# Attention times values in one 129-column pass, its accumulators in two PSUM banks and the other items' ring in two instead of three

## The chip, the core and the metric

The kernel runs on one core of a Trainium2 chip. The metric is device time in microseconds (us) of one execution. A core has a matrix engine (TensorE, "PE" in the profile, with its weight loads shown apart as "PEld"), a vector engine (VectorE, "DVE"), an activation engine (ScalarE, "ACT"), a general engine (GpSimd, "POOL") and a queue engine (SyncE, "SP") that here only issues transfers. PE writes its results to PSUM, 8 banks of 512 fp32 columns on 128 partitions; DVE and ACT read them there, POOL reads only SBUF. Engines run on their own and meet through semaphores.

## The reference, cut to what matters

For a sequence of 2048 tokens of width 128 (layer-normed to `xn`) the reference computes 16-head attention (64 columns a head, rotary positions plus a Fourier term on q and k) and a gate from a mixture of 64 small experts, and returns `x + attention * silu(ffn)`:

```
q = q * cos + rotate_half(q) * sin + fenc
k = k * cos + rotate_half(k) * sin + fenc
dots = einsum('bhid,bhjd->bhij', q, k) * scale
attn = softmax(dots, axis=-1)
out = einsum('bhij,bhjd->bhid', attn, v)
```

The change touches the last line: the product of the probabilities with the values, its accumulation and its normalisation.

## The kernel before

The first 210 us or so hold the layer norm, the experts and the gate. The rest is attention, and all the change lies in it. The 16 heads are taken as 8 pairs (`PAIRS`), each pair as 8 units (`UNITS`: 2 heads times 4 blocks of 512 queries), each unit as 8 steps (`STEPS`) of two 128-key tiles, so 512 steps. Every engine runs its own function `unit` over the same units and steps, and the order of the instructions is what each engine's program says.

In a step PE does the following (its `unit`, lines 623 to 640). `scores` (576) makes the scores of step L+3 (`LEAD`) for two key tiles, each by two passes of 512 columns (591, 592), into one of the two halves of `ps_s`, which has 4 banks. `times_v` (596) is called 8 times, for two key tiles and four 128-query tiles. Each call makes three passes with fp16 operands: the high part of the probabilities `ph` is loaded as weights and multiplied with 65 columns (64 high parts of the values and a column of ones, which gives the row sums; 615), the same `ph` is loaded again and multiplied with the 64 low parts of the values (617), and the low part of the probabilities `pl` is loaded and multiplied with the 65 columns again (618). All add up in `ps_o[:, qt, 0:65]`, whose four query tiles share one PSUM bank. Between these come the "other items" (`aux`, 409) of the list `items` (80): every step has two `max` items, one 512-column pass each (427) whose maximum DVE takes in one reduction (915). Some steps have a third item: `proj` (q and k of 512 tokens of the next head, three 512-column passes; DVE follows with two instructions, 930 and 932), `v` (values of the next head, twelve 64-column passes; DVE 937 and 939), `turn_max` (431; DVE 922 and 924), `turn_o` (four transposes of the normalised output, 445; ACT copies them out, 778) and `out_proj` (450; DVE 942). For each head, `proj` items stand in its steps 0, 3, 7 and 9 and `v` items in steps 15, 17, 21 and 23.

The other items are numbered k in one order for all engines (`ORDER`, 107 to 129) and write to `ps_a`. From k = 4 on, `aux_bank` (287) gives item k bank k mod 3. Before its first pass PE waits (416) for the semaphore `aux_free`, which DVE raises when it has finished with an item; `aux_before` (291) says how many items must be done: k-2, so that item k-3, which had the same bank, is read. Where that item was a `turn_o`, PE waits for ACT's copy (418).

ACT exponentiates: line 750 takes 1024 score columns to `ph`; lines 758 and 761 keep an fp32 copy for the low parts, which POOL (1143) or DVE (1019) takes as the difference to `ph`. `shared` (60) says which of the two does a step's first half. In the last step of a unit ACT also copies `ps_o[:, :, 0:65]` to `o_raw` (`take_sums`, 770 to 773) between the instructions 750 and 758; only then may PE start the next unit's `times_v` (602). DVE then takes reciprocals (`take_rec`, 1024) and POOL multiplies `o_raw` by them into `o_sb` (`normalise`, 1145 to 1151), at step 2 of the next unit; for the second head of a pair, PE's `turn_o` waits for that at step 4 (443).

Of the kernel before, what the change touches and what calls it, by code (L numbers as in the profile page):

```python
# [7 lines left out]
F32 = mybir.dt.float32  # L8
# [3 lines left out]
ALU = mybir.AluOpType  # L12
ACT = mybir.ActivationFunctionType
# [3 lines left out]
P = 128  # L17
# [4 lines left out]
DH = 64  # L22
# [3 lines left out]
QT = QC // P  # L26
STEPS = N // (2 * P)
UNITS = 2 * NQ
# [15 lines left out]
SCALE = DH ** -0.5  # L44
VW = 2 * DH + 2
OW = DH + 1
DMA = 16
MOVES_MAX = 4
MOVES_REST = 6
# [16 lines left out]
def dve_tiles(L):  # L66

    return sum(shared(i) for i in range(L))
# [71 lines left out]
def program(nc, x, w_head, wqkv_all, wf, bf, four, cos, sin, w_out, b_out, rw, rb, w1, b1, w2, b2, sb2,  # L140
            expand, eye, out):
    ctx = ExitStack()
    with ctx:
        def sb(name, shape, dt, where=ctx):
            return where.enter_context(nc.sbuf_tensor(name, shape, dt))

        def sem(name):
            return ctx.enter_context(nc.semaphore(name))
# [72 lines left out]
        v_sb = [sb(f"v_{a}", [P, NT, VW], F16) for a in range(2)]  # L221
        wo_sb = sb("wo_sb", [P, D], F32)
        pf = sb("pf", [P, PF, QC], F32)
        ph = sb("ph", [P, 4, 2 * QC], F16)
# [1 line left out]
        max_p = sb("max_p", [P, 2, QT, KC], F32)  # L226
        max_n = sb("max_n", [P, 2, P], F32)
        max_r = sb("max_r", [QT, 2, 2, P], F16)
        o_raw = sb("o_raw", [P, 2, QT, OW], F32)
        o_rec = sb("o_rec", [P, 2, QT], F32)  # L230
        o_sb = sb("o_sb", [P, NT, 2 * DH], F32)
        ot_sb = sb("ot_sb", [P, QC], F32)
# [4 lines left out]
        with ExitStack() as over:  # L237
            ps_y = over.enter_context(nc.psum_tensor("ps_y", [P, N], F32))
            ps_h = over.enter_context(nc.psum_tensor("ps_h", [P, 2, 2, 512], F32))
        ps_a = ctx.enter_context(nc.psum_tensor("ps_a", [P, 3, 512], F32))  # L240
        ps_o = ctx.enter_context(nc.psum_tensor("ps_o", [P, QT, P], F32))

        ps_s = ctx.enter_context(nc.psum_tensor("ps_s", [P, 2, 2, 512], F32))

# [22 lines left out]
        aux_ready, aux_free, ot_copied = sem("aux_ready"), sem("aux_free"), sem("ot_copied")  # L267
# [6 lines left out]
        exp_high, exp_dve, exp_pool = sem("exp_high"), sem("exp_dve"), sem("exp_pool")  # L274
        pl_dve, pl_pool = sem("pl_dve"), sem("pl_pool")
        pv_done, acc_copied = sem("pv_done"), sem("acc_copied")
        rec_ready, o_ready = sem("rec_ready"), sem("o_ready")
        const_ready, fin, stored = sem("const_ready"), sem("fin"), sem("stored")

        SMALL = 5  # L280
        out_v = out[0].rearrange("(t p) d -> p t d", p=P)

        def ring(k):

            return k % 3

        def aux_bank(k):

            return ps_a[:, ring(k) if k >= 4 else k % 2, :]

        def aux_before(k):

            if k < 7:
                return k - 1 if k < 4 else k
            return k - 2

        block = ctx.enter_context(nc.Block())

# [102 lines left out]
        def _(pe):  # L401
            mm = nc.tensor.matmul
# [65 lines left out]
            for i in range(NT):  # L468
                if i % 4 == 0:
                    pe.wait_ge(x_split, i // 4 + 1)  # L470
                dst = ps_h[:, i // 8, 1, (i % 8) * E:(i % 8 + 1) * E]
                t = slice(i * P, (i + 1) * P)
# [123 lines left out]
            def times_v(L, n, g):  # L596

                U = L // STEPS
                a = (U // NQ) % 2
                if n == 0:  # L600
                    if L % STEPS == 0 and not (isinstance(g, int) and U + UNITS * g == 0):
                        pe.wait_ge(acc_copied, U + UNITS * g)
                    if isinstance(g, int) and g == 0 and L == 0:
                        pe.wait_ge(aux_free, len(PRE))
                    if shared(L):
                        pe.wait_ge(pl_dve, dve_tiles(L + 1) + PAIR_DVE * g)
                    else:
                        pe.wait_ge(pl_pool, pool_tiles(L + 1) - 1 + PAIR_POOL * g)
                if n == QT:
                    pe.wait_ge(pl_pool, pool_tiles(L + 1) + PAIR_POOL * g)  # L610
                i, qt = n // QT, n % QT
                kt = 2 * (L % STEPS) + i
                dst = ps_o[:, qt, :]
                c = slice(i * QC + qt * P, i * QC + (qt + 1) * P)
                mm(dst[:, 0:OW], ph[:, L % 4, c], v_sb[a][:, kt, 0:OW], start=(kt == 0 and qt == 0), stop=False,  # L615
                   skip_group_check=True)
                mm(dst[:, 0:DH], ph[:, L % 4, c], v_sb[a][:, kt, VW - DH:VW], start=False, stop=False, skip_group_check=True)  # L617
                last = mm(dst[:, 0:OW], pl[:, L % 4, c], v_sb[a][:, kt, 0:OW], start=False, stop=(kt == NT - 1),  # L618
                          skip_group_check=True)
                if n == 2 * QT - 1:  # L620
                    last.then_inc(pv_done, 1)
# [20 lines left out]
            for k in range(4, len(PRE)):  # L642
# [3 lines left out]
                if k in (FIRST, FIRST + 3, FIRST + 6):  # L646
                    L = (k - FIRST) // 3
                    scores(L, 1, 0)
                    scores(L, 0, 0)
            k = len(PRE)  # L650
            k = unit(0, 0, k, False)
            for g in range(PAIRS - 1):
                for U in range(1, UNITS + 1):
                    k = unit(U, g, k, False)
            for U in range(1, UNITS):
                k = unit(U, PAIRS - 1, k, True)
# [6 lines left out]
        def _(act):  # L663
# [8 lines left out]
            for c in range(4):  # L672
                act.wait_ge(xt_ready, c + 1)
                t = slice(c * 512, (c + 1) * 512)
# [95 lines left out]
            def take_sums(U, g):  # L770

                act.wait_ge(pv_done, STEPS * U + PAIR_STEPS * g)
                nc.scalar.activation(o_raw[:, (U - 1) % 2, :, :], ps_o[:, :, 0:OW], ACT.Copy).then_inc(acc_copied, 1)  # L773

            def copy_turned(k):

# [26 lines left out]
            k = len(PRE)  # L803
            k = unit(0, 0, k, False)
            for g in range(PAIRS - 1):
                for U in range(1, UNITS + 1):
                    k = unit(U, g, k, False)
            for U in range(1, UNITS):
                k = unit(U, PAIRS - 1, k, True)
# [4 lines left out]
        def _(dve):  # L814
            V = nc.vector
# [38 lines left out]
            for c in range(4):  # L854
                t = slice(c * 512, (c + 1) * 512)
# [36 lines left out]
            for c in range(4):  # L892
                dve.wait_ge(cw_turned, c + 1)
                t = slice(c * 512, (c + 1) * 512)
# [12 lines left out]
            def aux(it, k, g, hn, first, vpar):  # L907
                kind = it[0]
                src = aux_bank(k)
                if kind == "turn_o":  # L910
                    return
                dve.wait_ge(aux_ready, k + 1)
                if kind == "max":
                    _, U, qt, kc = it
                    V.tensor_reduce(max_p[:, U % 2, qt, kc:kc + 1], src, AX.X, ALU.max).then_inc(aux_free, 1)  # L915
                elif kind == "turn_max":
                    U = it[1]
                    if not (isinstance(g, int) and U + UNITS * g < 2):

                        dve.wait_ge(max_rows, 2 * DMA * (U - 1) + 2 * DMA * UNITS * g)  # L920
                    src = src[0:QT, 0:P]
                    V.tensor_scalar(max_r[:, U % 2, 0, :], src, 1 / MAX_UNIT, None, ALU.mult).then_inc(max_high, 1)
                    dve.wait_ge(max_high, U + 1 + UNITS * g)
                    V.scalar_tensor_tensor(out=max_r[:, U % 2, 1, :], in0=src, scalar=1 / MAX_UNIT, in1=max_r[:, U % 2, 0, :],
                                           op0=ALU.mult, op1=ALU.subtract).then_inc(aux_free, 1)
                elif kind == "proj":
                    c = it[1]
                    if not (first and c < 2):
                        dve.wait_ge(lo_done, 4 * hn + (c - 1))
                    V.scalar_tensor_tensor(out=turn1[:, c % 2, :], in0=src, scalar=rope_scale[:, 0:1],  # L930
                                           in1=cos_sb[:, c * 512:(c + 1) * 512], op0=ALU.mult, op1=ALU.mult)
                    V.scalar_tensor_tensor(out=turn2[:, c % 2, :], in0=src, scalar=rope_scale[:, 0:1],  # L932
                                           in1=sin_sb[:, c * 512:(c + 1) * 512], op0=ALU.mult, op1=ALU.mult).then_inc(aux_free, 1)
                elif kind == "v":
                    src = src[:, 0:VT * DH].rearrange("p (t d) -> p t d", t=VT)
                    t = slice(VT * it[1], VT * it[1] + VT)
                    V.tensor_copy(v_sb[vpar][:, t, 0:DH], src).then_inc(v_high, 1)
                    dve.wait_ge(v_high, NV * hn + (it[1] + 1))
                    V.tensor_tensor(v_sb[vpar][:, t, VW - DH:VW], src, v_sb[vpar][:, t, 0:DH], ALU.subtract).then_inc(aux_free, 1)
                elif kind == "out_proj":  # L940
                    t = slice(QT * it[1], QT * it[1] + QT)
                    V.tensor_tensor(s_acc[:, t, :], src.rearrange("p (t d) -> p t d", t=QT), s_acc[:, t, :], ALU.add)\
                        .then_inc(aux_free, 1)
# [126 lines left out]
            k = len(PRE)  # L1070
            k = unit(0, 0, k, False)
            for g in range(PAIRS - 1):
                for U in range(1, UNITS + 1):
                    k = unit(U, g, k, False)
            for U in range(1, UNITS):
                k = unit(U, PAIRS - 1, k, True)
# [9 lines left out]
        def _(pool):  # L1086
            G = nc.gpsimd
# [57 lines left out]
            def normalise(U, g):  # L1145

                pool.wait_ge(rec_ready, U + UNITS * g)
                qc, a = (U - 1) % NQ, ((U - 1) // NQ) % 2
                G.tensor_tensor(o_sb[:, QT * qc:QT * qc + QT, a * DH:(a + 1) * DH],
                                o_raw[:, (U - 1) % 2, :, 0:DH],  # L1150
                                o_rec[:, (U - 1) % 2, :].unsqueeze(2).to_broadcast([P, QT, DH]), ALU.mult).then_inc(o_ready, 1)

            def unit(U, g, k, last):
# [21 lines left out]
            k = len(PRE)  # L1175
# [3 lines left out]
            k = unit(0, 0, k, False)  # L1179
            for g in range(PAIRS - 1):  # L1180
                for U in range(1, UNITS + 1):
                    k = unit(U, g, k, False)
            for U in range(1, UNITS):
                k = unit(U, PAIRS - 1, k, True)
# [56 lines left out]
```

## Time and profile before

| | us |
|---|---|
| median of 3 runs | 1429.09 (1427.25 to 1429.38) |
| the profiled execution | 1427.99 |
| its span, first to last instruction | 1426.1 |
| PE, PEld busy | 1364.4, 904.3 |
| DVE, ACT, POOL busy | 1243.3, 1168.0, 1116.3 |

A line of a view by groups gives line, engine, operation, what is written from what, shape and count, then busy time in us and the mean of one instruction in ns. A line of the timeline gives start and length in us, engine, line and operation; where there is a bracket it tells the idle time before and what ended it. The ends of PE's passes are modelled (a pass stands there longer than the distance to the next one), so PE's pace is read from the starts.

### The profile page before, as it was taken

The numbers are of one execution on the slowest core, as the hardware profiler recorded it, in microseconds if no ns is written. First come the engines' busy times: TensorE is split into PE (matmuls) and PEld (weight loads), VectorE is DVE, ScalarE is ACT, GpSimd is POOL, SyncE is SP. The second block draws the span as 40 slices with busy tenths as digits, with TensorE's granted clock in tenths as the row PEclk, the third lists the DMA queues.
The fourth block names the chain that finished last, engine by engine and source line by source line (L and its number), as shares of the span: only waits on it lengthen the run. The fifth ranks groups of instructions, "written<-read, shape, count | busy, mean of one in ns | idle before, by whom it ended". The sixth has DMA issues, their size and how long they took to land.

```text
span 1426.1 us, 42154 instructions
## 1 busy us (share of the span) xinstructions
PE 1364.4 (96%) x17520; PEld 904.3 (63%) x17520; DVE 1243.3 (87%) x2262; ACT 1168.0 (82%) x1846; POOL 1116.3 (78%) x993
## 2 busy tenths in 40 slices
PE   7879968999999999999999999999999999999997
PEld 5657843666666666666666666666666666666665
DVE  6857878989898989898989899988999899989894
ACT  4623414999899898999899989989999899999986
POOL 2657762979788978888798879887979797979866
PEclk7989976999999999999999999999999999999999
DMA  7000020303020302121121202020302030303101
GB/s 252 3 0 1 12 60 14 73 10 72 5 64 16 67 14 54 29 49 31 31 51 30 51 21 62 21 60 17 66 17 64 9 74 9 71 6 66 39 2 31
DMA packets 45903, 57.94 MB, mean 41 GB/s; under 512 B 10960, under 2 KB 30064, under 8 KB 44912
## 3 DMA queue, kind: packets, MB, share of 16 engines
q1 hardware_dynamic: 45712, 55.25, 16.4%
q8 instruction: 138, 2.26, 0.7%
q14 instruction: 53, 0.43, 0.1%
HBM read 12.09 MB, written 1.05 MB: 9 GB/s over the span
## 4 chain that ended last, share of the span: by engine, by line
PE 71%; DVE 12%; ACT 9%; issue 5%; DMA 1%; SPq 1%; POOL 1%; POOLq 0%; DVEq 0%
PE ps_s L591 12%; PE ps_a L427 12%; PE ps_s L592 12%; PE ps_o L618 7%; PE ps_o L617 7%; PE ps_o L615 6%; DVE max_p L915 4%; ACT ph L750 3%; ACT ps_s L761 3%; PE ps_a L450 2%; ACT pf L758 2%; DVE turn L932 1%; DVE pl L1019 1%; DVE turn L930 1%; PE ps_a L431 1%
## 5 line engine op out<-in xcount | busy, mean ns | idle before, releaser
L1143 POOL TENSOR_TENSOR pl<-pf,ph 128x512 f16<-128x512 f32 x640 | 732.6, 1162 | 193.6 <-ACT pf L758 191.2
L915 DVE TENSOR_REDUCE max_p<-ps_a 128x1 f32<-128x512 f32 x1024 | 687.6, 683 | 82.8 <-PE ps_a L427 71.5
L750 ACT ACTIVATE ph<-ps_s 128x1024 f16<-128x1024 f32 x512 | 529.9, 1035 | 99.7 <-PE ps_s L592 96.0
L617 PE MATMUL ps_o<-v,ph 128*128 128x64 f16 x4096 | 448.5, 193 | 0.0
L615 PE MATMUL ps_o<-v,ph 128*128 128x65 f16 x4096 | 447.9, 192 | 0.2 <-ACT o_raw L773 0.2
L618 PE MATMUL ps_o<-v,pl 128*128 128x65 f16 x4096 | 446.9, 192 | 0.0
L615 PEld LDWEIGHTS ps_o<-v,ph 128*128 128x128 f16 x4096 | 380.2, 96 | 66.5 <-ACT o_raw L773 0.6
L617 PEld LDWEIGHTS ps_o<-v,ph 128*128 128x128 f16 x4096 | 375.9, 96 | 69.7
L427 PE MATMUL ps_a<-km,qm 128*128 128x512 f16 x1024 | 392.8, 385 | 3.8 <-DMA km<-qk_hi 3.8
L591 PE MATMUL ps_s<-qm,km 128*128 128x512 f16 x1024 | 388.6, 379 | 7.9 <-DVE pl L1019 5.4
L592 PE MATMUL ps_s<-qm,km 66*128 66x512 f16 x1024 | 390.3, 381 | 0.0
L618 PEld LDWEIGHTS ps_o<-v,pl 128*128 128x128 f16 x4096 | 377.2, 98 | 0.0
L758 ACT ACTIVATE pf<-ps_s 128x512 f32<-128x512 f32 x640 | 373.7, 610 | 0.0
L1019 DVE TENSOR_TENSOR pl<-ps_s,ph 128x512 f16<-128x512 f32 x384 | 261.3, 680 | 20.9 <-ACT ps_s L761 18.6
L761 ACT ACTIVATE ps_s<-ps_s 128x512 f32<-128x512 f32 x384 | 238.6, 621 | 0.0
L427 PEld LDWEIGHTS ps_a<-km,qm 128*128 128x128 f16 x1024 | 101.1, 99 | 138.6 <-DVE max_p L915 15.9
L591 PEld LDWEIGHTS ps_s<-qm,km 128*128 128x128 f16 x1024 | 99.4, 97 | 91.5 <-DVE pl L1019 37.0
L1093 POOL TENSOR_TENSOR hid_lo<-hid,hid_hi 128x512 fp32r<-128x512 f32 x80 | 107.8, 1356 | 51.2 <-DVE hid_hi L962 36.8
L592 PEld LDWEIGHTS ps_s<-qm,km 66*128 66x128 f16 x1024 | 99.0, 97 | 53.0 <-issue 1.1
L701 ACT ACTIVATE hid<-ps_h,b_sb 128x512 f32<-128x512 f32 x80 | 54.8, 688 | 80.2 <-PE ps_h L407 72.6
L1130 POOL TENSOR_TENSOR swapped<-swapped,fenc 128x512 f32<-128x512 f32 x60 | 76.2, 1270 | 5.3 <-DMA swapped<-turn 5.0
L1132 POOL TENSOR_TENSOR turn<-turn,swapped 128x512 f32<-128x512 f32 x60 | 76.2, 1270 | 4.7
(152 smaller groups left out, 1472.7 us busy)
## 6 DMA issues: line engine op xcount, KB each, us to landing
swapped<-turn SPq DMA_DIRECT2D x256, 64.0 KB, 2.1
qm<-qk_hi SPq DMA_DIRECT2D x30, 128.0 KB, 2.4
km<-qk_hi SPq DMA_DIRECT2D x30, 128.0 KB, 2.4
qm<-qk_hi SPq DMA_DIRECT2D x60, 64.0 KB, 2.0
km<-qk_hi SPq DMA_DIRECT2D x60, 64.0 KB, 2.0
w_sb<-w SPq DMA_DIRECT2D x2, 1280.0 KB, 7.2
qm<-max_r SPq DMA_DIRECT2D x128, 1.0 KB
qm<-qk_lo SPq DMA_DIRECT2D x15, 128.0 KB, 2.4
```

The source lines that it names most:

```text
L427: last = mm(dst, qm1[a][:, q0:q0 + P], km1[a][:, kc * 512:(kc + 1) * 512], start=True, stop=True)
L591: mm(dst, km1[a][:, kt], qm1[a][:, q], start=True, stop=False)
L592: last = mm(dst, km2[a][0:DH + 2, kt], qm2[a][0:DH + 2, q], start=False, stop=True)
L615: mm(dst[:, 0:OW], ph[:, L % 4, c], v_sb[a][:, kt, 0:OW], start=(kt == 0 and qt == 0), stop=False, skip_group_check=True)
L617: mm(dst[:, 0:DH], ph[:, L % 4, c], v_sb[a][:, kt, VW - DH:VW], start=False, stop=False, skip_group_check=True)
L618: last = mm(dst[:, 0:OW], pl[:, L % 4, c], v_sb[a][:, kt, 0:OW], start=False, stop=(kt == NT - 1), skip_group_check=True)
L750: nc.scalar.activation(ph[:, L % 4, :].rearrange("p (i q) -> p i q", i=2), ps_s[:, L % 2, :, :], ACT.Exp, scale=SCALE)\
L758: nc.scalar.activation(pf[:, n % PF, :], ps_s[:, L % 2, i, :], ACT.Exp, scale=SCALE).then_inc(exp_pool, 1)
L761: nc.scalar.activation(ps_s[:, L % 2, 0, :], ps_s[:, L % 2, 0, :], ACT.Exp, scale=SCALE).then_inc(exp_dve, 1)
L915: V.tensor_reduce(max_p[:, U % 2, qt, kc:kc + 1], src, AX.X, ALU.max).then_inc(aux_free, 1)
L1019: V.tensor_tensor(pl[:, L % 4, 0:QC], ps_s[:, L % 2, 0, :], ph[:, L % 4, 0:QC], ALU.subtract).then_inc(pl_dve, 1)
L1143: G.tensor_tensor(pl[:, L % 4, c], pf[:, n % PF, :], ph[:, L % 4, c], ALU.subtract).then_inc(pl_pool, 1)
```

## The change

The low parts of the values move to the columns right behind the ones, so that high values, ones and low values are 129 neighbouring columns, and `ph` is loaded once and multiplied with all 129. Low-value products get columns of their own in the accumulator (65 to 128) and are added to the others later, by POOL. An accumulator of a query tile is now 256 columns apart from the next, so `ps_o` has two banks; `ps_a` gives one up, and the other items turn in two: item k waits for item k-2.

```diff
+VO = OW + DH
...
-        o_raw = sb("o_raw", [P, 2, QT, OW], F32)
+        o_raw = sb("o_raw", [P, 2, QT, VO], F32)
...
-        ps_a = ctx.enter_context(nc.psum_tensor("ps_a", [P, 3, 512], F32))
-        ps_o = ctx.enter_context(nc.psum_tensor("ps_o", [P, QT, P], F32))
+        ps_a = ctx.enter_context(nc.psum_tensor("ps_a", [P, 2, 512], F32))
+        ps_o = ctx.enter_context(nc.psum_tensor("ps_o", [P, QT, 2 * P], F32))
...
-        def ring(k):
-            return k % 3
         def aux_bank(k):
-            return ps_a[:, ring(k) if k >= 4 else k % 2, :]
+            return ps_a[:, k % 2, :]
         def aux_before(k):
-            if k < 7:
-                return k - 1 if k < 4 else k
-            return k - 2
+            return k - 1
...
-                mm(dst[:, 0:OW], ph[:, L % 4, c], v_sb[a][:, kt, 0:OW], start=(kt == 0 and qt == 0), stop=False,
+                mm(dst[:, 0:VO], ph[:, L % 4, c], v_sb[a][:, kt, 0:VO], start=(kt == 0 and qt % 2 == 0), stop=False,
                    skip_group_check=True)
-                mm(dst[:, 0:DH], ph[:, L % 4, c], v_sb[a][:, kt, VW - DH:VW], start=False, stop=False, skip_group_check=True)
                 last = mm(dst[:, 0:OW], pl[:, L % 4, c], v_sb[a][:, kt, 0:OW], start=False, stop=(kt == NT - 1),
...
-                nc.scalar.activation(o_raw[:, (U - 1) % 2, :, :], ps_o[:, :, 0:OW], ACT.Copy).then_inc(acc_copied, 1)
+                nc.scalar.activation(o_raw[:, (U - 1) % 2, :, :], ps_o[:, :, 0:VO], ACT.Copy).then_inc(acc_copied, 1)
...
-                    V.tensor_tensor(v_sb[vpar][:, t, VW - DH:VW], src, v_sb[vpar][:, t, 0:DH], ALU.subtract).then_inc(aux_free, 1)
+                    V.tensor_tensor(v_sb[vpar][:, t, OW:VO], src, v_sb[vpar][:, t, 0:DH], ALU.subtract).then_inc(aux_free, 1)
...
                 pool.wait_ge(rec_ready, U + UNITS * g)
+                both = o_raw[:, (U - 1) % 2, :, 0:DH]
+                G.tensor_tensor(both, both, o_raw[:, (U - 1) % 2, :, OW:VO], ALU.add).then_inc(o_added, 1)
+                pool.wait_ge(o_added, U + UNITS * g)
                 G.tensor_tensor(o_sb[:, QT * qc:QT * qc + QT, a * DH:(a + 1) * DH],
-                                o_raw[:, (U - 1) % 2, :, 0:DH],
+                                both,
```

## Rows read from the trace of the kernel before

**Rows 1.** The page: busy time of each engine, and the chain that ended last.

```profile
PE 1364.4 (96%) x17520; PEld 904.3 (63%) x17520; DVE 1243.3 (87%) x2262; ACT 1168.0 (82%) x1846; POOL 1116.3 (78%) x993
...
PE 71%; DVE 12%; ACT 9%; issue 5%; DMA 1%; SPq 1%; POOL 1%; POOLq 0%; DVEq 0%
```

**Rows 2.** Busy time of each engine and granted clock in one pair of heads.

```profile
746.39:894.74 148.35, 147.50 (x2106) 96.35 (x2105) 135.57 (x246) 135.47 (x217) 125.38 (x115) 1.00 0.18 39
```

**Rows 3.** Groups of instructions by line, shapes apart.

```profile
L615 PE MATMUL ps_o<-v,ph 128*128 128x65 f16 x4096 | 447.9, 192 | 0.2 <-ACT o_raw L773 0.2
...
L615 PEld LDWEIGHTS ps_o<-v,ph 128*128 128x128 f16 x4096 | 380.2, 96 | 66.5 <-ACT o_raw L773 0.6
...
L758 ACT ACTIVATE pf<-ps_s 128x512 f32<-128x512 f32 x640 | 373.7, 610 | 0.0
...
L1149 POOL TENSOR_TENSOR o_sb<-o_raw,o_rec 128x256 f32<-128x256 f32 x64 | 39.8, 622 | 1.6 <-DVE o_rec L1024 1.6
...
L773 ACT ACTIVATE o_raw<-ps_o 128x260 f32<-128x260 f32 x64 | 25.3, 396 | 16.6 <-PE ps_o L618 16.6
```

**Rows 4.** Timeline of PE: one step's times_v, first and next, then a v item likewise.

```profile
606.18 0.19 PE L615 MATMUL ps_o<-v,ph 128*128 128x65 f16 x1
...
606.90 0.38 PE L591 MATMUL ps_s<-qm,km 128*128 128x512 f16 x1
...
644.90 0.19 PE L405 MATMUL ps_a<-w_hi,xh 128*128 128x64 f16 x1
...
645.25 0.19 PE L615 MATMUL ps_o<-v,ph 128*128 128x65 f16 x1
```

**Rows 5.** Timeline of DVE in the first half of one head.

```profile
617.99 0.73 DVE L932 SCALAR_TENSOR_TENSOR turn<-ps_a,rope_scale,sin_sb 128x512 f32<-128x512 f32 x1
...
626.70 0.74 DVE L932 SCALAR_TENSOR_TENSOR turn<-ps_a,rope_scale,sin_sb 128x512 f32<-128x512 f32 x1
...
634.00 0.68 DVE L915 TENSOR_REDUCE max_p<-ps_a 128x1 f32<-128x512 f32 x1
```

**Rows 6.** Timeline of PE in the same head, single passes.

```profile
618.02 0.38 PE L427 MATMUL ps_a<-km,qm 128*128 128x512 f16 x1
...
619.40 0.38 PE L427 MATMUL ps_a<-km,qm 128*128 128x512 f16 x1
619.97 0.39 PE L591 MATMUL ps_s<-qm,km 128*128 128x512 f16 x1 [0.19 <-DVE pl L1019]
...
627.14 0.38 PE L427 MATMUL ps_a<-km,qm 128*128 128x512 f16 x1
627.36 0.19 PE L615 MATMUL ps_o<-v,ph 128*128 128x65 f16 x1
...
633.95 0.38 PE L427 MATMUL ps_a<-km,qm 128*128 128x512 f16 x1
...
634.38 0.38 PE L592 MATMUL ps_s<-qm,km 66*128 66x512 f16 x1
634.74 0.39 PE L427 MATMUL ps_a<-km,qm 128*128 128x512 f16 x1
...
637.46 0.63 PE L445 MATMUL ps_a<-eye_sb,o_sb 128*128 128x128 f32 x4
...
639.38 0.38 PE L427 MATMUL ps_a<-km,qm 128*128 128x512 f16 x1
...
676.74 0.38 PE L427 MATMUL ps_a<-km,qm 128*128 128x512 f16 x1
```

**Rows 7.** Timeline of ACT: one copy of the sums, two copies of transposes.

```profile
626.26 0.39 ACT L773 ACTIVATE o_raw<-ps_o 128x260 f32<-128x260 f32 x1 [0.56 <-PE ps_o L618]
...
639.12 0.61 ACT L778 ACTIVATE ot_sb<-ps_a 128x512 f32<-128x512 f32 x1
...
676.93 0.61 ACT L778 ACTIVATE ot_sb<-ps_a 128x512 f32<-128x512 f32 x1
```

**Rows 8.** Timeline of POOL: one normalisation.

```profile
635.42 0.61 POOL L1149 TENSOR_TENSOR o_sb<-o_raw,o_rec 128x256 f32<-128x256 f32 x1
```

More of the change, by code:

```diff
@@ L276, in program @@
         pv_done, acc_copied = sem("pv_done"), sem("acc_copied")
-        rec_ready, o_ready = sem("rec_ready"), sem("o_ready")
+        rec_ready, o_added, o_ready = sem("rec_ready"), sem("o_added"), sem("o_ready")
         const_ready, fin, stored = sem("const_ready"), sem("fin"), sem("stored")
```

## The prediction

> **What bounds the kernel now.** I read the page first: PE is busy 96% of the span and holds 71% of the chain that ended last; no other engine holds more than 12% [rows 1]. Then one pair of heads in the view of stretches: 148.35 us, of which PE is busy 147.50, DVE 135.57, ACT 135.47 and POOL 125.38, at a granted clock of 1.00, the 2.4 GHz level [rows 2]. So in the attention part, some 85% of the time, PE's own work sets the pace, and any time in which PE waits that it did not wait before is added to the end, while time taken off PE's passes comes off the end, except where DVE is behind and PE would only reach its next wait sooner.
>
> Then the timeline, to get PE's real pace: a 65-column pass stands there with 192 ns [rows 3], but the next starts much sooner. In one step the 24 passes of the product with the values run from 606.18 to 606.90 [rows 4]: 0.72 us, 30.0 ns a pass, 90.0 ns a triple. 65 columns at 2.4 GHz are 27.1 ns, so each pass has about 2.9 ns beside its columns. The twelve 64-column passes of a v item run from 644.90 to 645.25 [rows 4]: 29.2 ns, of which 26.7 are columns and 2.5 the rest. The passes are paid by the column.
>
> **What the merged pass saves.** The columns stay the same (65 + 64 + 65 against 129 + 65); what goes is one pass's fixed part and one weight load. 129 columns are 53.75 ns; with a fixed part of 2.5 to 2.9 ns the merged pass takes 56.3 to 56.7, with the 30.0 of the other 86.3 to 86.7, so 3.3 to 3.7 ns a triple. No row shows an fp16 pass of 129 columns. At the best end both fixed parts vanish (80.8 ns, 9.2 saved); at the worst the pass takes as long as the 96 ns record of its weight load [rows 3] (126 ns, 36 lost). I take 3.3, since both rows nearest in kind give it: 4096 triples [rows 3] make **13.5 us saved**, 1.7 us in each pair.
>
> The record of a weight load is three times as long as the distance between passes, and 63% PEld busy [rows 1] stands beside 96% PE, so loads are hidden behind passes here. The Trainium skill, "TensorE: Matmul & The Clock Gate", section "Back-to-back issue gap", says otherwise of streams in which every pass has its own load: some 81 ns a pass at 128 columns and 131 at 512. By it the merged pass would lose about 21 ns a triple, an estimate of 86 us in all; the trace does not agree with it at the other widths, where 65 columns take 30.0 ns.
>
> **What two banks cost.** Here I went item by item. An item's passes may now start only when the item two before it has been read, not three. Where the trace already has such a wait for a bank, the pass starts 0.06 us after DVE ends: the reduction that began at 634.00 ends at 634.68 [rows 5], the pass that needs its bank starts at 634.74 [rows 6]. So I set, for every item of a pair, the end of the reader of the item two before, plus 0.06, against the start of the item's first pass. Most have room: with DVE not behind, an item is read well before the next user of its bank comes, about a step later. There is no room in two kinds of place.
>
> First, behind a `proj`. DVE spends two instructions on it and still owes the reductions around it and its own low part. The max that comes two items after the second `proj` of this head starts at 618.02, while DVE is done with that `proj` at 617.99 + 0.73 = 618.72 [rows 5, 6]: PE would wait 0.76 us. Part is not new: at 619.97 PE waits anyway, 0.35 us beyond the 0.22 that the pass at 619.40 needs [rows 6], for a low part of DVE, which does not come later through PE's wait. That leaves 0.41. Behind the third, DVE is done at 627.44 [rows 5] and the max is due at 627.14 [rows 6]: 0.36. Behind the fourth, a whole train is late: the max at 633.95 needs the bank of the reduction that ends at 634.68 [rows 5, 6], 0.79 late, of which the present wait at 634.74 (0.36 after the pass at 634.38, which needs 0.22) [rows 6] takes 0.14 back: 0.65. Between the trains DVE has caught up and waits for PE, so they add: 1.4 us in this head. The second head of the pair, walked the same way, comes to a little less; I take 1.3. Projections run within 15 heads: **19.5 us**.
>
> Second, behind a `turn_o`, whose reader is ACT, in the order of its exponentials. One copy ends at 639.73 [rows 7], the second item after it is due at 639.38 [rows 6]: 0.41 late. Another ends at 677.54 [rows 7], due 676.74 [rows 6]: 0.86. These are two of the four of a pair; the third, read the same way, gives a quarter of a us and the fourth falls into a train: 1.5 us, and with the last pair, where PE no longer sets the end, counted half, 7.5 pairs: **11.3 us**. The v and `turn_max` items come to some hundredths each and are left out.
>
> While DVE is behind, a faster PE gains nothing: about 609 to 620 and 627 to 637 in this head, 21 of 74 us, so 28% of the 13.5 us, **3.8 us, are not received**.
>
> **The rest.** ACT's copy of the sums goes from 260 columns (396 ns) to 516, about the 610 ns of 512 columns [rows 3]: 0.21 us more. The copy at 626.26 ends at 626.65 [rows 7] and the pass that waits for it starts at 627.36 [rows 6], behind four score passes and two max items: 0.71 us of room, of which 0.06 go to the signal, so the 0.21 lie beside PE's work. Without that cover they would cost 64 times 0.21, 13 us. Queued behind the copy on ACT are the exponentials for POOL and DVE, and ACT has 13 us idle in a pair [rows 2]. POOL's added sum is one more instruction on the same 256 columns, about 622 ns [rows 3], and a wait for itself of about 0.06: 0.7 us. Behind it stand POOL's low parts, with 23 us idle in a pair [rows 2], and PE's `turn_o`: the normalisation ends at 636.03 [rows 8], the transposes start at 637.46 [rows 6], 1.4 us of room. Hidden too, but at the end, where the last unit's sums go through ACT, DVE, POOL and PE with nothing beside, copy and sum count in full (0.9 us), and POOL's sum for the unit before stands among low parts that PE then waits for (0.6): **1.5 us**. DVE's write of the low values starts at an odd column now; it is 64 instructions of the kind shown, taken at no change, between none and 64 times 0.1 us. The transfers, and so SP's queue, are the same.
>
> **Sum.** -13.5 + 3.8 + 19.5 + 11.3 + 1.5 = +22.6 us on the profiled execution's 1428.0 (span 1426.1; the median of the runs is 1.1 above): **1450.6 us**. The ends of this case: the waits a quarter smaller, 3.7 ns saved and none lost behind DVE gives +9, 1437; the waits half larger, because a PE held up delivers the next item late and lets DVE starve in turn, gives about +38, 1466.
>
> **Rivals.** *Faster: the fixed part goes entirely.* With a wider pass covering the next weight load, a triple could fall to the bare 80.8 ns: 37.7 us saved, against 30.8 of waits and 1.5 at the end, nothing lost behind DVE: 1423.6. It decides from 7.9 ns a triple (32.3 us over 4096) on. For it: each pass has a few ns beside its columns. Against: 64-column and 65-column passes, of different operands, keep 2.5 to 2.9 ns [rows 4]. *No change: half the waits are taken up*, by present waits that go or by items that come to PE's queue in another rhythm: 15.4 + 1.5 - 13.5 = +3, 1431, and with 3.7 ns about 1429. Against: PE has hardly any waits to give back, it is idle 0.85 us a pair [rows 2], and the waits that follow the late items are already taken off. *Much slower: the wide pass is not hidden behind its load.* At the 96 ns record [rows 3] it loses 36 ns a triple, 147 us, and with the waits about 1590; the price by the skill's page stands above. Against: passes of 65 columns do not pay that record now. *The change does not do what it says:* the instructions are plain in the diff, so only the size is open.
>
> **How the numbers follow.** What a measurement of this kernel can tell from no change is about 0.2%, 2.9 us. My case, waits over saving, has 0.78 with the part above 1466 in it; the wide pass that pays its load 0.02; together 0.80 for slower. No change 0.07, faster 0.13. The range from 1426 to 1470 leaves out the faster rival and the far end of the slower ones; the likeliest case's own ends are 1437 and 1466.
>
> **What would show each step.** In the timeline the merged pass should be followed after 56 to 57 ns and the other after 30. A pair of heads should take 151 us instead of 148.35. In the waits, PE's passes and loads of line 427 should wait for DVE's maxima and second `proj` instruction, and for ACT's copy of the transposes, several times as long as now; DVE should wait for PE longer. ACT's copy near 610 ns, two POOL instructions of about 620 ns a unit, neither with PE waiting. Wrong, if a triple falls below 82 ns, or if the items behind `proj` and `turn_o` start without delay.

## The result and the profile after

The changed kernel takes 1473.22 us (median; 1470.05 to 1476.24) against 1428.31 for the kernel before in the same comparison: ratio 1.031, interval 1.0293 to 1.0326, so 44.9 us slower. The profiled execution took 1473.57 us with a span of 1471.7. Line numbers of the kernel after are mostly five or six lower than those of before; each group named below has its tile beside it.

The page of the kernel after, the lines that answer to [rows 1]:

```profile
PE 1380.5 (94%) x13424; PEld 879.0 (60%) x13424; DVE 1253.7 (85%) x2262; ACT 1180.7 (80%) x1846; POOL 1155.5 (79%) x1057
...
PE 54%; DVE 19%; ACT 16%; issue 7%; POOL 1%; DMA 1%; SPq 1%; POOLq 0%; DVEq 0%
```

PE has a quarter fewer instructions, and its share of the chain fell from 71% to 54%; what it lost went mostly to DVE and ACT. One pair of heads in the view of stretches, to be set beside [rows 2]:

```profile
1133.67:1287.49 153.82, 148.91 (x1593) 92.86 (x1592) 136.75 (x245) 137.05 (x217) 130.31 (x123) 1.00 0.17 38
```

A pair takes 153.82 us where it took 148.35. Between the two profiled executions (45.6 us apart in span) 37.9 us arise over the seven pairs of the table below, and the rest ahead of them and behind them.

The groups that answer to [rows 3] (L610 is the merged pass, L767 ACT's copy, L1144 POOL's added sum, L1146 its normalisation), and the timeline of one step's passes:

```profile
L610 PE MATMUL ps_o<-v,ph 128*128 128x129 f16 x4096 | 456.6, 220 | 0.8 <-ACT o_raw L767 0.4 <-POOL pl L1137 0.2
...
L1144 POOL TENSOR_TENSOR o_raw<-o_raw 128x256 f32<-128x256 f32 x64 | 41.4, 647 | 1.5 <-DVE o_rec L1018 1.5
...
L1146 POOL TENSOR_TENSOR o_sb<-o_raw,o_rec 128x256 f32<-128x256 f32 x64 | 39.9, 623 | 5.0
L767 ACT ACTIVATE o_raw<-ps_o 128x516 f32<-128x516 f32 x64 | 39.4, 615 | 16.7 <-PE ps_o L612 16.7
```

```profile
1166.79 0.22 PE L610 MATMUL ps_o<-v,ph 128*128 128x129 f16 x1
1166.84 0.19 PE L612 MATMUL ps_o<-v,pl 128*128 128x65 f16 x1
1166.87 0.22 PE L610 MATMUL ps_o<-v,ph 128*128 128x129 f16 x1
...
1167.31 0.38 PE L586 MATMUL ps_s<-qm,km 128*128 128x512 f16 x1
```

Six triples, now of two passes each, take 0.52 us, 86.7 ns each, where a triple took 90: the passes did become cheaper by what was expected. The waits for items' banks are what grew. From the view of waits (who waited for whom, us in total, times, longest), one line of the kernel before, then those of the kernel after:

```profile
PEld ps_a L427 <- DVE max_p L915: 15.9, 37, 0.9
```

```profile
PEld ps_a L422 <- DVE max_p L909: 106.4, 218, 1.9
...
PEld ps_a L422 <- DVE turn L926: 50.5, 60, 1.0
...
PE ps_a L422 <- DVE turn L926: 20.9, 59, 0.5
...
PE ps_a L422 <- ACT ot_sb L772: 12.2, 22, 0.8
```

To have them apart I took, for seven pairs (first pass of item 88 to that of item 1208), the distance of every pass's start to the next start. What exceeds the usual distance for its width (217 ns for 512 columns, 29.5 for 64 or 65, 56 and 57 for 128 and 129, 112 for an fp32 pass) by over 20 ns is a wait, put down to the item that PE goes on with:

| us in seven pairs | before | after | only two banks (`ring2`) |
|---|---|---|---|
| total | 1039.0 | 1076.9 | 1071.2 |
| passes | 1015.6 | 1003.3 | 1016.6 |
| waits | 23.4 | 73.6 | 54.5 |
| of these: max two items after a proj | 0 | 29.1 | 25.3 |
| max two after a turn_o | 0 | 15.4 | 14.2 |
| max two after a max | 0 | 16.3 | 5.6 |
| scores, for DVE's low part | 7.1 | 1.3 | 0 |

The passes give 12.3 us and the waits take 50.2. The two largest groups are few and long (77 waits in the kernel after), the third is many and short (119).

### The profile page after: what moved, and what is told of

Its sections match the earlier page's. It is cut to its first block, busy times and chain, and to the rows that moved or that the text cites. A ratio compares the mean times of both kernels' runs of the same rounds, so it can differ in the third digit from the quotient of the medians.

```text
span 1471.7 us, 34024 instructions
## 1 busy us (share of the span) xinstructions
PE 1380.5 (94%) x13424; PEld 879.0 (60%) x13424; DVE 1253.7 (85%) x2262; ACT 1180.7 (80%) x1846; POOL 1155.5 (79%) x1057
## 4 chain that ended last, share of the span: by engine, by line
PE 54%; DVE 19%; ACT 16%; issue 7%; POOL 1%; DMA 1%; SPq 1%; POOLq 0%; DVEq 0%
PE ps_a L422 10%; PE ps_o L610 9%; PE ps_s L586 9%; PE ps_s L587 9%; DVE max_p L909 7%; ACT ph L744 7%; PE ps_o L612 5%; ACT ps_s L755 4%; ACT pf L752 3%; DVE pl L1013 2%; DVE turn L926 2%; DVE turn L924 2%; PE ps_a L445 2%; POOL pl L1137 1%; PE ps_h L400 1%
## 5 line engine op out<-in xcount | busy, mean ns | idle before, releaser
L909 DVE TENSOR_REDUCE max_p<-ps_a 128x1 f32<-128x512 f32 x1024 | 691.1, 686 | 102.0 <-PE ps_a L422 90.5
L610 PE MATMUL ps_o<-v,ph 128*128 128x129 f16 x4096 | 456.6, 220 | 0.8 <-ACT o_raw L767 0.4
L422 PE MATMUL ps_a<-km,qm 128*128 128x512 f16 x1024 | 396.4, 388 | 44.3 <-DVE turn L926 20.9
L612 PE MATMUL ps_o<-v,pl 128*128 128x65 f16 x4096 | 436.6, 192 | 0.0
L612 PEld LDWEIGHTS ps_o<-v,pl 128*128 128x128 f16 x4096 | 363.7, 98 | 69.1 <-issue 0.8
L610 PEld LDWEIGHTS ps_o<-v,ph 128*128 128x128 f16 x4096 | 372.2, 97 | 49.6 <-POOL pl L1137 0.9
L1013 DVE TENSOR_TENSOR pl<-ps_s,ph 128x512 f16<-128x512 f32 x384 | 262.8, 684 | 34.7 <-ACT ps_s L755 34.4
L422 PEld LDWEIGHTS ps_a<-km,qm 128*128 128x128 f16 x1024 | 100.1, 98 | 260.0 <-DVE max_p L909 106.4
L755 ACT ACTIVATE ps_s<-ps_s 128x512 f32<-128x512 f32 x384 | 239.0, 622 | 0.0
L586 PEld LDWEIGHTS ps_s<-qm,km 128*128 128x128 f16 x1024 | 99.7, 97 | 60.1 <-DVE pl L1013 17.3
L695 ACT ACTIVATE hid<-ps_h,b_sb 128x512 f32<-128x512 f32 x80 | 54.9, 688 | 78.6 <-PE ps_h L402 73.6
L1100 POOL TENSOR_TENSOR qk_lo<-turn,qk_hi 128x512 f16<-128x512 f32 x64 | 74.7, 1166 | 4.5 <-ACT qk_hi L688 4.5
L953 DVE TENSOR_TENSOR hid<-ps_h,hid 128x512 f32<-128x512 f32 x64 | 44.1, 689 | 31.6 <-ACT hid L695 31.5
```

What stands on the lines that cost most here:

```text
L422: last = mm(dst, qm1[a][:, q0:q0 + P], km1[a][:, kc * 512:(kc + 1) * 512], start=True, stop=True)
L586: mm(dst, km1[a][:, kt], qm1[a][:, q], start=True, stop=False)
L610: mm(dst[:, 0:VO], ph[:, L % 4, c], v_sb[a][:, kt, 0:VO], start=(kt == 0 and qt % 2 == 0), stop=False, skip_group_check=True)
L755: nc.scalar.activation(ps_s[:, L % 2, 0, :], ps_s[:, L % 2, 0, :], ACT.Exp, scale=SCALE).then_inc(exp_dve, 1)
L1013: V.tensor_tensor(pl[:, L % 4, 0:QC], ps_s[:, L % 2, 0, :], ph[:, L % 4, 0:QC], ALU.subtract).then_inc(pl_dve, 1)
```

## The experiments

Every run has its own comparison with the kernel before, whose median was 1427.7 to 1428.8 in them.

**Two banks alone** (`ring2`), the kernel before with

```diff
         def aux_bank(k):
-            return ps_a[:, ring(k) if k >= 4 else k % 2, :]
+            return ps_a[:, k % 2, :]
         def aux_before(k):
...
-            return k - 2
+            return k - 1
```

> The kernel before with one edit: the other items turn in two banks, all passes as they were. Theory A (the ring is the whole loss): the loss without the merged pass's saving of 4096 times about 3.1 ns, 12.7 us, and without the longer copy and the added sum at the end, some 2 us: 1473 + 13 - 2, so 1476 to 1486. Theory B (a third or more of the loss comes from the wider accumulator, the longer copy of ACT and POOL's added sum): 1445 to 1465.

1466.71 us, ratio 1.0271 (1.0256 to 1.0287): 38.5 us slower. Neither expectation holds. The ring is most of the loss, but not all of it, since the loss without the saving should have been larger than with it. So the saving of the passes does not reach the end, or something else takes it back.

**Two banks only from the units on** (`pre3`), the kernel before with `k % 3` up to the last item of `PRE` and `k % 2` from there.

> The kernel before with the other items in three banks up to the last item ahead of the units, and in two banks from there on. Theory A': the two banks cost some 4 us already in the stretch ahead of the units, where PE's clock is at the lower level for part of the time: 3 to 5 us below the run with two banks throughout. Rival: that stretch is DVE's and costs nothing (my prediction): within 1.5 us of the run with two banks throughout.

1461.89 us, ratio 1.024 (1.0225 to 1.0255), 4.8 below the run above, as theory A' had it: the stretch ahead of the units does cost. In the timeline of PE of the kernel before, six maxima stand there as one train; in that of `ring2` (where they are L421, and their reductions L909) PE stops for 0.19 us behind every second one:

```profile
216.60 3.59 PE L427 MATMUL ps_a<-km,qm 128*128 128x512 f16 x6
```

```profile
218.54 1.21 PE L421 MATMUL ps_a<-km,qm 128*128 128x512 f16 x2 [0.19 <-DVE max_p L909]
219.94 1.21 PE L421 MATMUL ps_a<-km,qm 128*128 128x512 f16 x2 [0.19 <-DVE max_p L909]
```

Two maxima take 1.40 us instead of 1.20. The granted clock of that stretch is 0.50, the 1.2 GHz level, in both kernels (view of stretches, the kernel before, then `ring2`; the columns are those of [rows 2], the last three clock, share of the DMA engines and GB/s):

```profile
217.20:224.40 7.20, 7.18 (x13) 1.25 (x12) 7.20 (x13) 2.07 (x3) 0.55 (x1) 0.50 0.00 0
```

```profile
218.50:226.50 8.00, 7.03 (x12) 1.24 (x12) 7.38 (x12) 1.65 (x2) 0.55 (x1) 0.50 0.00 0
```

DVE is busy without a break there in the kernel before (7.20 of 7.20 us) and starves with two banks (7.38 of 8.00). A pass stands there with 0.61 us instead of 0.38, so the likely reason, which no run tries at another clock, is that the way from the freeing of a bank to the next reduction takes longer than DVE has work for in the other bank.

**The merged pass without the wide accumulator.** A pass of 128 columns, which leaves out the low part of one of the 64 value columns, lets the accumulators fit into one bank. With two banks for the items (`m128_ring2`) and with three (`m128_ring3`), the kernel after with the edit below (DVE's and POOL's instructions for the low values at 63 columns to match; `ps_a` has room for three banks again, of which `m128_ring2` uses two)

```diff
-VO = OW + DH
+VO = P
...
-        ps_o = ctx.enter_context(nc.psum_tensor("ps_o", [P, QT, 2 * P], F32))
+        ps_o = ctx.enter_context(nc.psum_tensor("ps_o", [P, QT, P], F32))
```

> The kernel after with a 128-column pass (the low part of one of the 64 value columns is left out), so that the accumulators fit into one bank; the other items still turn in two banks. Theory A: the second bank of the accumulators is nothing by itself, within 3 us of the kernel after: 1470 to 1476. Theory B: 1440 to 1465, as accumulators spread over two banks no longer cost anything.

1470.96 us (1469.13 to 1476.28), as the kernel after within its spread, so theory A holds: two banks under the accumulators cost nothing by themselves that these runs can tell.

> The same 128-column pass (the low part of one of the 64 value columns is left out) with accumulators in one bank, and the other items in three banks as before; longer copy and added sum stay. Theory A: only the saving and the longer end are left: 1428 - 13 + 2, so 1414 to 1420. Theory B: 1428 to 1445.

1426.91 us, ratio 0.9989 (0.9979 to 0.9998). Neither range holds, and my theory that the ring is the whole loss falls here: with three banks the saving should have stood in the time, and 1 us of it does. Against 1470.96 the third bank is worth 44.0 us in this kernel, more than the 38.5 that it is worth to the kernel before. In the seven pairs of the profiled execution, which took 1431.15 us, the passes take 999.3 us, 16.3 less than before, and the waits 37.7, 14.3 more, 9.3 of them at the scores that wait for DVE's low part.

**Where the saving goes: ACT's copy and POOL's sum.** Five kernels. With three banks and the 128-column pass, POOL's sum taken out (`m128r3_noadd`), and the copy cut back to 65 columns as well (`m128r3_short`); both leave the low-value products out of the result:

```diff
-                G.tensor_tensor(both, both, ..., ALU.add).then_inc(o_added, 1)
-                pool.wait_ge(o_added, U + UNITS * g)
...
-                nc.scalar.activation(o_raw[:, (U - 1) % 2, :, :], ps_o[:, :, 0:VO], ACT.Copy).then_inc(acc_copied, 1)
+                nc.scalar.activation(o_raw[:, (U - 1) % 2, :, 0:OW], ps_o[:, :, 0:OW], ACT.Copy).then_inc(acc_copied, 1)
```

> The 128-column pass with three banks and the copy of 128 columns a tile (512 in all), POOL's added sum gone; the low-value products are left out of the result. Theory C: as with the sum, less some 1 to 2 us at the end: 1424 to 1427. Theory P (POOL's added sum gives the saving back, as low parts queue behind it): 1410 to 1416. Theory D: 1423 to 1427.

> The 128-column pass with three banks for the other items, and ACT's copy back to 65 columns a tile (260 in all), POOL's added sum gone; the low-value products are computed and left out of the result. Theory C (the 16 us that the passes save are given back through ACT's longer copy, 64 times 0.21 us on a path that PE's scores wait for): 1410 to 1416. Theory D (they are given back because DVE, and what feeds it, sets the pace behind the projections, copy or no copy): 1422 to 1428.

1423.46 us (ratio 0.9963, 0.9952 to 0.9973) and 1416.43 (0.9916, 0.99 to 0.9932). The copy is worth 7.0 us and the sum 3.5, where the prediction had 1.5 for both. That rules out theory P (the sum gives the saving back) and theory D (copy or no copy); C's ranges are missed by half a us. And the longer copy alone, in the kernel before (`long_copy`; the 65 columns of each tile are copied twice in one instruction):

```diff
-                nc.scalar.activation(o_raw[:, (U - 1) % 2, :, :], ps_o[:, :, 0:OW], ACT.Copy)
+                nc.scalar.activation(o_raw[:, (U - 1) % 2, :, :].rearrange(..., h=2), ps_o[:, :, 0:OW].unsqueeze(2).to_broadcast([P, QT, 2, OW]), ACT.Copy)
```

> The kernel before with one edit: ACT copies the 65 columns of each tile twice (520 in all) in the same instruction; passes and banks as before, the result the same. Theory C: 1438 to 1442 (64 times 0.21 us, in full). Theory D and my prediction (the copy lies beside PE's work): 1428 to 1431.

1436.42 us, ratio 1.0052 (1.0037 to 1.0067): 7.6 us of the 64 times 0.21 (13.4). Neither expectation holds: about half of the copy is hidden, half is not. From the views of waits, 300 to 1400 us, of the kernel before and of this run:

```profile
PEld ps_s L591 <- DVE pl L1019: 30.4, 73, 2.2
...
DVE pl L1019 <- ACT ps_s L761: 11.8, 36, 3.2
```

```profile
PEld ps_s L591 <- DVE pl L1019: 39.6, 102, 2.2
DVE pl L1019 <- ACT ps_s L761: 23.7, 72, 0.5
```

DVE waits twice as long for ACT's fp32 copies, which stand behind the copy of the sums, and PE's scores then wait longer for DVE. In the accounting of the seven pairs PE's waits grow by 6.5 us, 3.4 of them at the scores and 3.1 at the `turn_max` items, whose first pass waits for DVE too.

The same in the kernel after: both cut back (`after_short`) and the sum alone (`after_noadd`), with the two edits above; both leave the low-value products out of the result.

> The kernel after with ACT's copy back to 65 columns a tile (260 in all) and POOL's added sum gone; the low-value products are computed and left out of the result. Two banks for the other items and the 129-column pass stay. By the three-bank runs copy and sum cost 10.5 us, so 1463 from the kernel after. Theory N (with two banks most of the passes' saving is taken back by longer waits): 1459 to 1465, within 8 us of the run with two banks and the old passes (1466.7). The step of my prediction (28 parts in 100 are not received): 1466.7 less 0.72 times 12.7, so 1455 to 1459.

> The kernel after with POOL's added sum gone and the longer copy kept; the low-value products are left out of the result. It splits the 13.7 us between the kernel after (1473.2) and its run with neither (1459.5). If the copy is the larger part, as with three banks (7.0 against 3.5): 1467 to 1470. If the sum is the larger part with two banks, as PE's transposes wait for it: 1459 to 1466.

1459.52 us (1457.70 to 1462.56) and 1471.53 (1469.01 to 1472.94). The first lies at the lower end of theory N's range, the second above both of its expectations: with two banks the copy costs 12.0 us, nearly all of its length, and the sum's 1.7 lie within the spread of the runs. By the seven pairs it is 10.7 for the copy and 0.5 for the sum. The path can be followed at one unit's first item. Timelines of the kernel after, then of the run with neither (ACT, DVE, PE; L767 is the copy, L755 an fp32 copy for DVE, L1013 DVE's low part, L422 a max):

```profile
1236.79 0.65 ACT L767 ACTIVATE o_raw<-ps_o 128x516 f32<-128x516 f32 x1
...
1237.75 0.68 ACT L755 ACTIVATE ps_s<-ps_s 128x512 f32<-128x512 f32 x1
...
1238.45 0.69 DVE L1013 TENSOR_TENSOR pl<-ps_s,ph 128x512 f16<-128x512 f32 x1 [0.50 <-ACT ps_s L755]
1239.06 0.68 DVE L909 TENSOR_REDUCE max_p<-ps_a 128x1 f32<-128x512 f32 x1
...
1239.27 0.38 PE L587 MATMUL ps_s<-qm,km 66*128 66x512 f16 x1
1239.80 0.39 PE L422 MATMUL ps_a<-km,qm 128*128 128x512 f16 x1
```

```profile
1230.02 0.44 ACT L767 ACTIVATE o_raw<-ps_o 128x260 f32<-128x260 f32 x1
...
1230.76 0.68 ACT L755 ACTIVATE ps_s<-ps_s 128x512 f32<-128x512 f32 x1
...
1231.47 0.69 DVE L1013 TENSOR_TENSOR pl<-ps_s,ph 128x512 f16<-128x512 f32 x1 [0.29 <-ACT ps_s L755]
1232.08 0.68 DVE L909 TENSOR_REDUCE max_p<-ps_a 128x1 f32<-128x512 f32 x1
...
1232.50 0.38 PE L587 MATMUL ps_s<-qm,km 66*128 66x512 f16 x1
1232.82 0.39 PE L422 MATMUL ps_a<-km,qm 128*128 128x512 f16 x1
```

From the copy's start to the fp32 copy it is 0.96 us against 0.74; DVE idles 0.50 against 0.29; its reduction, queued behind, is later by that; and the max that needs its bank starts 0.53 after the scores' pass instead of 0.32, of which that pass itself needs 0.22. Here the 0.21 of the copy arrive at PE undiminished. Over the seven pairs the copy and the sum together add 10.8 us of waits, 6.8 of them at a max two items after a max and 2.2 at a max two after a `proj`.

**Which item's bank.** In the kernel before with two banks, `proj` (`own_proj`), `turn_o` (`own_turno`) or both (`own_both`) get the third bank to themselves:

```diff
+            if k < len(PRE):
+                b = k % 2
+            elif it[0] in OWN:
+                b = 2
+            else:
+                b, turn = turn % 2, turn + 1
```

> The kernel before with max, v, turn_max and out_proj items in two banks and proj and turn_o items in the third bank by themselves; two banks ahead of the units. By the waits in the run with two banks throughout (25.3 us behind proj, 14.2 behind turn_o, 5.6 behind max, in seven pairs), the first two go and some 8 us stay in the loop, beside 5 ahead of it: 1432 to 1442. If the waits only move to the next item (DVE is simply too slow there): 1450 to 1462.

> The kernel before with proj items in the third bank by themselves and all others, turn_o among them, in two banks; two banks ahead of the units. If the waits behind proj and behind turn_o are apart from each other, the 14 us behind turn_o come on top of the run with both kinds by themselves (1445.6): 1456 to 1461. If freeing the one also shifts the other: 1446 to 1454.

> The kernel before with turn_o items in the third bank by themselves and all others, proj among them, in two banks; two banks ahead of the units. The wait behind turn_o goes, 14 of the 38 us, if nothing moves up behind it: 1450 to 1455. If the wait moves to the next item as it did in part behind proj: 1456 to 1464.

1445.60, 1462.11 and 1449.37 us. Against 1466.71, a bank for `turn_o` gives 17.3 us and one for `proj` 4.6, both 21.1. The first lies between its two expectations, the second 1.1 us above the range for waits that are apart, the third 0.6 below its own. The waits behind `turn_o`, where ACT reads, are paid in full: with a bank for it the other waits of the seven pairs stay as they are (25.4 behind `proj`, 5.7 max behind max). Those behind `proj` mostly move on: they go from 25.3 us to 0 with a bank for `proj`, while max behind max rises from 5.6 to 12.5 and `turn_max` behind max from 0.4 to 11.6 (it is 5.9 in the kernel before). DVE is behind there, and PE meets it at the next item.

## Why the prediction was wrong

The direction and the main mechanism held, and the time (1473.2) lies above the range (1426 to 1470). From run to run the 44.9 us are: two banks +38.5, the merged pass -7.2 (1466.7 to 1459.5), the copy +12.0, the sum +1.7. These prices hold in this order; with three banks and the 128-column pass it is -12.4, +7.0 and +3.5, and the third bank is then worth 44 to 46. The prediction's terms, in its order:

- *The triple, 3.3 ns saved.* Right: 12.3 us over the 3584 triples of seven pairs are 3.4 ns. The rivals of a 96 ns pass and of bare columns are out. By the page "TensorE: Matmul & The Clock Gate" of the Trainium skill (section "Back-to-back issue gap") the merged pass would have come near 81 ns; the trace does not agree, the next pass starts 50 to 60 ns after it.
- *28 parts in 100 not received.* Too small. With two banks and no other cost, 7.2 of about 14 us arrive, so half is not received (in the seven pairs 5.5 of 13.7). Even with three banks only two thirds do, 12.4 (1428.8 to 1416.4) of the 18.6 that a 128-column pass saves (16.3 in seven pairs, taken to eight). PE is the busiest engine, but DVE and ACT are close behind it; the likely reading, not tried apart, is that they hold PE up in more places than the two trains that I looked at.
- *The waits for banks, 30.8 us.* Mis-sized: two banks alone cost 38.5. Behind `turn_o` I had 11.3, and a bank of its own gives 17.3: behind the first three `turn_o` of a pair the waits are 0.82, 0.37 and 1.01 us in the kernel after, where I read 0.41, a quarter and 0.86. Behind `proj` I had 19.5; the accounting of `ring2` finds 25.3 there in seven pairs, yet a bank of its own gives back 4.6, since most of the wait turns up at the next items. So the price of a late `proj` is not one number that can be read item by item. The item that waits longest, in the kernel after:

```profile
1155.28 0.61 ACT L772 ACTIVATE ot_sb<-ps_a 128x512 f32<-128x512 f32 x1
...
1154.80 0.38 PE L587 MATMUL ps_s<-qm,km 66*128 66x512 f16 x1
1156.03 0.38 PE L422 MATMUL ps_a<-km,qm 128*128 128x512 f16 x1 [0.85 <-ACT ot_sb L772]
```

- *"There is no room in two kinds of place", and no term for the stretch ahead of the units.* Wrong, twice. Max behind max, where I saw room, makes 16.3 us of waits in seven pairs of the kernel after; each is small, and there are 119. (The `v` and `turn_max` items that I left out do stay at hundredths each.) The stretch ahead of the units costs 4.8 us.
- *"The 0.21 lie beside PE's work."* **The step that failed furthest**, with the sum's 0.7: 1.5 us predicted for both, 13.7 measured, of which the copy is 12.0. I had measured the room of the one pass that waits for the copy itself, 0.71 us, and that pass hardly waits (0.4 us in all, L610 above). I named the exponentials that stand behind the copy, but set ACT's idle time of a whole pair against them. The idle time lies elsewhere: at a unit's start DVE waits for just these instructions, and PE for DVE.
- *DVE's write at an odd column, no change.* Right: 427 ns (L933) against 424 (L939).
- *No change, faster, much slower.* They needed half of the waits to be taken up, a triple near 82 ns or one near 126. None was so. Two of their sums are off: from the forecast's 1428.0 the faster one comes to 1422.6 and not 1423.6, the much slower one to about 1606 and not 1590; the forecast does not hang on either. And the 0.85 us that PE was said to be idle in a pair come from modelled ends: by the starts of the passes it waits 3.3 us a pair (23.4 in seven) in the kernel before.

Left open: the 12 us that the loop loses even with `proj` and `turn_o` in a bank of their own were split by the accounting alone, and no run separates them; nor does one show what takes the part of the saving that does not arrive.

## What to carry to other kernels

Where an instruction grows on an engine that is 91% busy, ask not only who waits for that instruction but who waits for those queued behind it, at that very place; the engine's idle time over a long stretch does not answer it. Losing a buffer shows as many small waits beside the few large ones (119 beside 77 here), so count the small ones and multiply, and ask who reads the buffer: here a wait for an engine that was behind mostly moved to the next item when it was removed, and one for an engine that merely came late in its order was paid in full. When the busiest engine gets lighter by 1% and the next two stand at 91%, only part of that 1% may arrive, here half to two thirds.

## What the runs showed of the hardware that was not expected

The fixed part of a small pass is not the same for all: in the kernel before, the mean distance to the next start is 29.4 ns for the first pass of a triple (65 columns), 31.6 for the second, with one column less, and 29.6 for the third, where another triple follows. After the second and after the third other weights come, so a change of weights alone does not explain the 31.6, and no run shows what does. The merged pass takes the place of the first two. And in the stretch at the lower clock level ahead of the units, a ring of two banks was too short where one of three was not: 1.40 us for two maxima against 1.20.
